# A 320-element GpSimd memset behind each gather of images 1 to 3

## What was changed

Behind each gather of images 1 to 3 GpSimd waits for a semaphore that its own previous memset has raised, and writes zeros to 320 fp32 elements of a new buffer on one partition. No other engine waits for this semaphore or reads this buffer. Image 0 has no such memsets.

```diff
@@ -20,6 +20,7 @@
 SLOTS = 12
+PAUSE = 320
 AHEAD = SLOTS // HT - 1
@@ -257,6 +258,7 @@
         tick = sb("tick", [1, 1 + 2 * UNITS])
+        pause = sb("pause", [1, PAUSE])
         patch = sb("patch", [P, SLOTS, 4, P])
@@ -328,7 +330,7 @@
-        ticked = sem("ticked")
+        ticked, paced = sem("ticked"), sem("paced")
@@ -497,6 +499,9 @@
+            pool.sem_inc(paced, 1)
+            paused = [0]
+
             def gather(u, ib):
                 table = patches_n if ib else patches_0
                 h, k = u // TAPS, u % TAPS
@@ -512,6 +517,10 @@
                     pool.indirect_dma_start(patch[:, n % SLOTS].rearrange("p a c -> p (a c)"), None, table,
                                             bass.IndirectOffsetOnAxis(ap=idx_all[:, ib, e:e + 1], axis=0))\
                         .then_inc(gathered[n % SLOTS], 16)
+                    if ib:
+                        pool.wait_ge(paced, paused[0] + 1)
+                        pool.memset(pause[:], 0.0).then_inc(paced, 1)
+                        paused[0] += 1
```

## The program it belongs to

```python
def _L0_conv_ref(x, ...):
    out = relu(_bn(conv1x1(x), bn1_s, bn1_b))              # 512 -> 128 channels
    offset = conv3x3(out, off_w) + off_b                   # 18 channels: (y, x) of 9 taps
    out = _deform_conv3x3(out, offset, conv2_w)            # bilinear: 4 corners, weighted, per tap and pixel
    out = relu(_bn(out, bn2_s, bn2_b))
    return relu(_bn(conv1x1(out), bn3_s, bn3_b) + x)       # 128 -> 512

def _L1_conv_ref(x, W, b):
    gs = feature_l2norm(local_self_correlation(x, 5))      # 25 channels
    return relu(conv1x1(concat([x, gs]), W) + b)

x = _L0_conv_ref(x, ...)
x = _L1_conv_ref(x, ...)
x = _L2_conv_ref(x, ...)    # bottleneck 1x1, 3x3, 1x1 with residual, 128 wide
x = _L3_conv_ref(x, ...)    # the same with scale and bias
```

## Baseline

| | before |
|---|---|
| median of three runs | 678.1 us (676.35 to 680.37) |
| profiled execution, time / span | 683.15 us / 681.0 us |
| TensorE matmul busy (PE) | 587.0 us (86%) |
| VectorE busy (DVE) | 439.3 us (65%) |
| ScalarE busy (ACT) | 373.4 us (55%) |
| GpSimd busy (POOL) | 360.7 us (53%) |
| share of the chain that ended last: PE / POOL / issue | 46% / 30% / 7% |
| of it: gathers (L512) / ticks (L510) | 25% / 5% |
| gathers of images 1 to 3 | 216, mean 1015 ns |
| ticks | 144, mean 406 ns |

### One profiled run, no edit

How to read it: one execution, slowest core, us unless ns; L and a number is a source line. 1 busy time by engine, 2 the same in 40 slices (tenths; PEclk the granted TensorE clock), 3 DMA queues, 4 the chain that set the end, 5 groups by cost and what they waited for, 6 DMA issues and landing times.

```text
span 681.0 us, 8371 instructions
## 1 busy us (share of the span) xinstructions
PE 587.0 (86%) x2560; PEld 425.9 (63%) x2560; DVE 439.3 (65%) x1287; ACT 373.4 (55%) x762; POOL 360.7 (53%) x453
## 2 busy tenths in 40 slices
PE   5948884467979979999798799999797899999988
PEld 2645472127747756788476466886564677977766
DVE  3257699763988777449887784588877764452312
ACT  3246364654755586556555775565656856435632
POOL 2288878835588888404888886037888800000000
PEclk9969987778989989999989999999899799999989
DMA  8689996426246666552456666514566713000003
GB/s 310 211 247 346 377 338 204 154 82 212 77 141 193 206 194 185 179 187 62 138 162 200 191 206 218 186 36 120 169 193 193 202 51 135 32 1 0 1 0 123
DMA packets 46950, 110.04 MB, mean 162 GB/s; under 512 B 6575, under 2 KB 14831, under 8 KB 46778
## 3 DMA queue, kind: packets, MB, share of 16 engines
q0 software_dynamic: 23040, 75.52, 36.8%
q1 hardware_dynamic: 23866, 34.00, 14.2%
HBM read 96.94 MB, written 12.55 MB: 161 GB/s over the span
## 4 chain that ended last, share of the span: by engine, by line
PE 46%; POOL 30%; issue 7%; DVE 7%; DMA 5%; ACT 4%; SPq 0%; DVEq 0%; ACTq 0%; POOLq 0%
POOL patch L512 25%; PE bank L544 11%; PE bank L545 11%; PE bank L546 11%; POOL tick L510 5%; PE bank L663 4%; PE bank L699 3%; PE bank L709 2%; DMA patch<-patch_table,idx_all 2%; DVE samp L1041 2%; DMA patch<-patch_tables,idx_all 2%; ACT ring L804 1%; PE bank L561 1%; PE bank L689 1%; PE bank L579 1%
## 5 line engine op out<-in xcount | busy, mean ns | idle before, releaser
L1041 DVE SCALAR_TENSOR_TENSOR samp<-patch,wgt_all,samp 128x128 f32<-128x128 f32 x864 | 238.0, 346 | 56.9 <-ACT samp L839 55.3
L512 POOL DMA_INDIRECT patch<-patch_tables,idx_all x216 | 219.2, 1015 | 49.1 <-issue 34.9
L839 ACT ACTIVATE samp<-patch,wgt_all 128x128 f32<-128x128 f32 x288 | 102.5, 395 | 92.0 <-DMA patch<-patch_tables,idx_all 54.8
L510 POOL TENSOR_TENSOR tick<-tick 1x1 f32<-1x1 f32 x144 | 58.5, 406 | 108.7 <-DVE samp L1041 82.5
L512 POOL DMA_INDIRECT patch<-patch_table,idx_all x72 | 77.4, 1074 | 16.8 <-issue 12.5
L699 PE MATMUL bank<-sampT,w 128*128 128x512 f32 x144 | 81.2, 649 | 3.8 <-ACT sampT L845 3.8
L689 PE MATMUL bank<-ident_r,samp 128*128 128x128 f32 x288 | 48.6, 295 | 40.0 <-DVE samp L1041 39.9
L689 PEld LDWEIGHTS bank<-ident_r,samp 128*128 128x128 f32 x288 | 36.4, 150 | 63.4 <-DVE samp L1041 56.9
L804 ACT ACTIVATE ring<-bank,prm 128x512 f32<-128x512 f32 x64 | 44.2, 700 | 47.0 <-PE bank L546 23.9
L1063 DVE TENSOR_TENSOR xs_low<-ring,xs_high 128x512 fp32r<-128x512 f32 x64 | 43.2, 690 | 31.1 <-ACT xs_high L808 31.1
L544 PE MATMUL bank<-x_high,l1w_high 128*128 128x512 f32 x128 | 56.5, 442 | 0.7 <-ACT ring L804 0.7
(11 more groups left out here) (166 smaller groups left out, 1192.4 us busy)
## 6 DMA issues: line engine op xcount, KB each, us to landing
res<-in_x SPq DMA_DIRECT2D x32, 256.0 KB, 3.5
out_y<-ring SPq DMA_DIRECT2D x32, 256.0 KB, 2.0
xa<-in_x SPq DMA_DIRECT2D x7, 1024.0 KB, 9.4
patch<-patch_tables,idx_all POOLq DMA_INDIRECT x216, 3.6
patch_tables<-midT SPq DMA_DIRECT2D x11, 256.0 KB, 9.9
patch<-patch_table,idx_all POOLq DMA_INDIRECT x72, 5.5
xa<-in_x SPq DMA_DIRECT2D x4, 256.0 KB, 5.0
xa<-in_l1wt SPq DMA_DIRECT2D x1, 1024.0 KB, 13.8
```

Of the source, the lines that this page charges most:

```text
L510: pool.tensor_tensor(tick[:, p:p + 1], tick[:, 0:1], tick[:, 0:1], ALU.add).then_inc(ticked, 1)
L512: pool.indirect_dma_start(patch[:, n % SLOTS].rearrange("p a c -> p (a c)"), None, table, bass.IndirectOffsetOnAxis(ap=idx_all[:, ib, e:e ...
L839: act.activation(samp[:, u % 2, t, :], patch[:, n % SLOTS, 0, :], ACT.Copy, scale=wgt_all[:, ib, (HT * h + t) * TAPS + k, 0:1]).then_inc(w ...
L1041: dve.scalar_tensor_tensor(o_, g_, w_, o_, ALU.mult, ALU.add).then_inc(blended, 1)
```

## On the chip

New time over old: 1.0558, so slower.

The median of ten runs is 718.34 us (712.92 to 721.25) with the memsets, against 679.92 us for the kernel before in the same comparison. The ratio is 1.0558 (95% interval 1.0518 to 1.0599), a loss of 38.4 us.

A forecast was written before the change was run, and what follows sets the result against it. GpSimd was taken to bound one stretch of each of images 1 to 3. 29 pairs x 0.56 us is 16.2 us, less 2 us of lead: about 14 us an image, 43 us for three, hence 722 us, range 705 to 740.

The forecast's parts named there:

- the strongest way to end not slower: Images 1 to 3: memsets run while GpSimd waits for freed slots and landing data; time stays near 678 us (same: 0.05).
- The cost of a pair of gathers: GpSimd, images 1 to 3: gap inside a pair grows 0.30 to about 0.50 us, tick gap by 0.355: 0.56 us a pair.
- the memset at 0.355 us: Each added memset of 320 elements takes about 355 ns, if one partition costs as much as many.
- the pairs behind the stretch: After the first 20 pairs, nine more of each image run only about 2 us ahead of TensorE, at 0.56 us each.
- Memsets held up: Some memsets may be delayed as some ticks are (3.35 us against 0.18 us free), adding a few us.

## Looking back

### Why the prediction was right, and which term was too large

The forecast was 722 us (705 to 740); the time is 718.3 us. It forecast a loss of about 43 us where 38.4 us were measured.

**The main cause.** GpSimd issues each gather into one of 12 buffers (the patch slots), and before each pair of gathers it waits until VectorE's blends have freed them and does a one-element addition, the tick. In each of images 1 to 3 there is a stretch of 40 gathers, some 60 us long, in which GpSimd's own instructions set the pace: the patch slots are free in time, and the chain that ended last runs from gather to gather; in image 2 TensorE is busy for 51 of 59 us there, but the gathered data comes to it only at GpSimd's pace. The memsets stand on that path. With memsets at 39 gathers around this stretch alone the kernel took 711.6 us, 31.8 us over the 679.8 us of the kernel before; with memsets at the other 33 gathers alone it took 686.6 us. In the traces with all memsets and with none the stretch grew by 12.9, 10.2 and 11.1 us in the three images, together 34.3 us; the rest of the three images grew by 3.9 us.

**That the pace is GpSimd's own, and not that of freed slots or landing data.** The prediction named as the strongest way to end not slower that the memsets run in time in which GpSimd waits for slots and data anyway. The trace after refutes it: in image 2's stretch GpSimd went from 49.59 us busy in 59.00 us to 62.95 us busy in 69.23 us, and the idle time did not take the memsets in, except for 3.1 us. The real waits lie outside the stretch: GpSimd's waits for VectorE's blends fell from 82.5 to 61.1 us, so some of the memsets' 76.8 us was indeed paid from idle time, at no cost.

**The cost of a pair of gathers.** The prediction took the memset at 0.355 us, from rows of memsets on 96 and 128 partitions; on one partition the rows show 355 to 360 ns, so the number of partitions made no visible difference. It took half of the 0.30 us of issue inside a pair as hidden behind the memset, hence 0.20 + 0.355 = 0.56 us a pair. The trace shows a gap of 0.51 us there, an undisturbed pair became 0.54 us longer (3.10 against 2.56 us), and the 20 pairs of a stretch 0.57 us each on the mean (34.3 us / 60). With memsets behind the first gather of each pair alone the loss was 13.3 us, about a third of the whole and not half. With memsets of one element in place of 320 it was 4.2 us: their length is what costs.

**The memset's length.** The rows show 355 ns for 320 elements and 88 ns for one, which makes 267 ns / 319 = 0.84 ns an element. The Trainium skill's page "GPSIMD Engine Reference", section "Elementwise — side-by-side cycle accounting", gives 1.03 cycles per element for a body with k of at most 2, bound by the read and write ports; it does not name the memset. At the 1.2 GHz of the page's section "Specifications" that makes an estimate of 0.86 ns, and the rows agree with it.

**The term that was mis-sized: the pairs behind the stretch.** The prediction let nine more pairs of each image count, since GpSimd was thought to be only about 2 us ahead of TensorE there: 9 x 0.56 - 2 = 3 us an image. No row stood behind the 2 us. There are eight such pairs, since 56 gathers of an image follow the release and not 58, and the traces show +1.4, +2.6 and 0.0 us behind the stretch, 1.3 us on the mean. GpSimd's lead over the last transposes is above 3 us (8 x 0.57 - 1.3), and the traces show it directly: from the start of an image's last gather to the start of its last transpose it took 10.6, 10.3 and 12.2 us in the three images before and 6.9, 7.2 and 7.5 us after, so the lead took in 3.1 to 4.7 us of the delay. Over three images the term was 5 us too large, which is the difference between 43 and 38.

**The granted clock as a rival.** Behind the stretch the chain is mostly TensorE's, and there a lower clock could cost time too. In image 2 the granted clock was 1.00 in that part before and 0.95 after (us, then busy us and count of PE, PEld, DVE, ACT and POOL, granted clock, DMA share, GB/s; before, then after):

```profile
381.56:453.89 72.33, 67.80 (x322) 51.52 (x323) 46.72 (x119) 46.80 (x93) 34.00 (x44) 1.00 0.54 169
```

```profile
402.47:476.00 73.53, 68.39 (x311) 52.05 (x312) 44.81 (x112) 45.72 (x91) 44.75 (x72) 0.95 0.52 165
```

So a part of image 2's 2.6 us may be the clock's. But memsets cost time there at an equal clock as well. The part from the 40th gather to the next image's first blends, in images 1 and 2, can be compared over four kernels: two have memsets in it (memsets everywhere, or outside the stretch alone), two have none (the kernel before, and the one with memsets in the stretch alone). Where its mean clock was 0.98 it took 81.5 and 81.5 us with memsets and 80.1 and 78.4 us without; where it was 1.00, 80.7 us with and 79.2 and 78.1 us without. In image 3 the part took 159.6 to 159.8 us in all four. The lower clock therefore leaves the size of the mis-sized term open by an estimated microsecond or two.

The stretch itself grew at a nearly equal clock too. With memsets of one element two of the stretches had a clock of 0.94 and took 58.4 and 60.4 us; with the 320-element memsets one had 0.95 and took 70.1 us (from the tick that releases GpSimd to the 40th gather).

**Memsets held up.** The prediction allowed a few microseconds for memsets that would be delayed as some of GpSimd's one-element additions are, one of which took 3.35 us where a free one takes 0.18 us. None was: the longest of 216 took 360 ns.

What stays uncertain is small: the executions spread by some 1% about their median, so the loss with the memsets outside the stretch alone, 6.8 us by the medians, has an interval of about 2.6 to 8.2 us by the ratio. How it divides among the images is known from single executions only.

### What to carry to other kernels

An engine that is busy 53% of the span, as GpSimd was here before the change, can still set the time alone for some 60 of the 140 us of an image: look for stretches of the chain in which its instructions follow each other with no releaser but "issue". Price an added instruction there at its full length less the part of the issue time that runs beside it (here about 0.15 of 0.30 us), and at nothing where the engine waits for slots. Measure the lead of the consumers behind such a stretch instead of guessing it, since it decides how far the delay carries. The same sum says what work taken off this GpSimd stretch might be worth; that was not tried.

### What the runs showed of the hardware that was not expected

In this kernel no GpSimd memset was held up beside VectorE, while some one-element additions were. The tick at 333.24 us took 3.35 us, to 336.59 us, and for all that time VectorE was in instructions with two tensor inputs (start us, us, what; after):

```profile
331.50 3.23 DVE L1050 SCALAR_TENSOR_TENSOR samp<-patch,wgt_all,samp 128x128 f32<-128x128 f32 x12
334.66 1.88 DVE L1072 TENSOR_TENSOR xs_low<-ring,xs_high 128x512 fp32r<-128x512 f32 x3
336.46 3.23 DVE L1050 SCALAR_TENSOR_TENSOR samp<-patch,wgt_all,samp 128x128 f32<-128x128 f32 x12
```

The third of these groups ran until 339.69 us. Wholly beside it stood a memset, which took its usual 0.36 us; the gather behind the memset, which began beside the same group, took 2.70 us where most take 0.95 to 0.97 us:

```profile
337.90 0.36 POOL L522 MEMSET pause<- 1x320 f32 x1
338.42 2.70 POOL L517 DMA_INDIRECT patch<-patch_tables,idx_all  x1 [0.16 <-issue]
```

The Trainium skill's "GPSIMD Engine Reference", section "Specifications", names contention on the shared SBUF interfaces with VectorE instructions that have two SBUF inputs. The long tick agrees with it, though it ended while VectorE went on with such instructions. The memsets, which only write, were spared (355 to 360 ns each, over 216), and the ticks, which also read, were not. No run here separates reads from writes in any other way, so the cause of this difference is argued and not shown.
